# A cross-interaction tower on one core: GpSimd's gathers regrouped, half buffers for VectorE's small products, and form 0 by load for the last three pairs

### Which function is being tuned?

```python
e = jnp.stack([tbl_0[ids[:, 0]], ..., tbl_31[ids[:, 31]]], axis=1)   # 512 x 32 x 16
x0 = e
xk = x0
for W in (W0, W1, W2):              # (32, 32, 64), (32, 64, 64), (32, 64, 64)
    xk = relu(einsum('bmd,bhd,mhk->bkd', x0, xk, W))
    outs.append(sum(xk, axis=2))
h = concatenate([*outs, dense_ctx], axis=1)          # 512 x 208
h = maximum(h @ W_top1 + b_top1, 0.0)                # 208 x 512
h = maximum(h @ W_top2 + b_top2, 0.0)                # 512 x 256
y = h @ W_top3                                       # 256 x 1
```

### Which lines change?

Before, GpSimd gathers 18 groups, waits for the first selection, and then gathers groups of 4 with waits for VectorE's units being used. After, it gathers 8 once form 0 of layer 1 is selected for the first pair, 18 for the second and 4 for the third, and then 8 after each stage's products. Units 0 to 11 of VectorE, those of the pairs of 16 samples and the first two of layer 2, get six half buffers in the place of three whole ones. Layer 1 of pairs 6 and 7 (the seventh and the eighth) gets its form 0 by load, as the ninth had it; all loads go through one buffer. In stage (1, 7) GpSimd does six of the eight products and not four. ScalarE's order is another for the last pairs, and layer 0's sums for pairs 6 and 7 pass from ScalarE to VectorE.

```diff
@@ -34,6 +34,8 @@
 
 NV = 3
 NZP = 3
+
+SMALL = 12
 R0_SLOTS, R1_SLOTS = 3, 3
 GATHERED = 4
 
@@ -53,7 +55,9 @@
 
 LAYERS = [_stage for _stage in STAGES if _stage[0] > 0]
 LAYERS.remove((2, 0))
-SELECTED = [_stage for _stage in LAYERS if _stage[0] == 1 and _stage[1] < NP - 1]
+
+LOADED = 6
+SELECTED = [_stage for _stage in LAYERS if _stage[0] == 1 and _stage[1] < LOADED]
 BY_LOAD = [_stage for _stage in LAYERS if _stage not in SELECTED]
 
 HALVES = 3
@@ -61,7 +65,7 @@
 
 def pool_chunks(n, p):
 
-    few = {(1, 0): 0, (1, 1): 0, (2, 0): 0, (1, 2): 2, (2, 5): 4, (2, 6): 6, (2, 7): 6, (2, 8): 4}
+    few = {(1, 0): 0, (1, 1): 0, (2, 0): 0, (1, 2): 2, (2, 5): 4, (1, 7): 6, (2, 6): 6, (2, 7): 6, (2, 8): 4}
     return few.get((n, p), 4 if n == 1 else 2)
 
 
...
@@ -259,6 +260,13 @@
         def x0_rows(p, t):
             return x0_dram[p, t, 0:ROWS * columns(p)].rearrange("(r c) -> r c", r=ROWS)
 
+        def z_unit(unit, p):
+
+            if unit < SMALL:
+                slot, half = divmod(unit % (2 * NV), 2)
+                return z_vector[:, slot, :, :, half * C // 2:half * C // 2 + columns(p)]
+            return z_vector[:, unit % NV, :, :, 0:columns(p)]
+
         def result_of(n, p):
 
             return result[1] if (n, p) == (2, NP - 1) else result[n]
@@ -379,23 +387,15 @@
             first = GATHERS_BEFORE[4] + 2
             gather(0, first)
 
-            pool.wait_ge(selected, SELECTED.index((1, 0)) + 1)
-            for unit in ((1, 0, 0), (1, 0, 1), (0, 1, 0), (1, 1, 0), (1, 1, 2), (2, 0, 0), (2, 0, 1)):
-                gather(first, first + 4)
-                first += 4
-                if unit == (0, 1, 0):
-                    pool.wait_ge(selected, SELECTED.index((1, 1)) + 1)
-                pool.wait_ge(z_vector_used, VECTOR_AT[unit] + 1)
-            gather(first, first + 2)
-            first += 2
-            gather(first, first + 6)
-            first += 6
+            for p, count in enumerate((8, 18, 4)):
+                pool.wait_ge(selected, SELECTED.index((1, p)) + 1)
+                gather(first, first + count)
+                first += count
             for n, p in STAGES:
                 if pool_units(n, p):
                     products(n, p)
-                    gathers = 4 if (n, p) == (2, 1) else 8
-                    gather(first, first + gathers)
-                    first += gathers
+                    gather(first, first + 8)
+                    first += 8
 
         @block.scalar
         def _(act):
@@ -436,20 +436,21 @@
                         elif (n + 1, p - 1) in SELECTED:
                             act.wait_ge(selected, SELECTED.index((n + 1, p - 1)) + 1)
                         for t in range(2):
-                            if n == 1 and p > 1:
-                                act.wait_ge(xj0_loaded[t], 16 * (p - 1))
+                            if (n + 1, p - 1) in BY_LOAD:
+                                act.wait_ge(xj0_loaded[t], 16 * (BY_LOAD.index((n + 1, p - 1)) + 1))
                             act.wait_ge(xj1_loaded[n][t], 16 * p)
                 nc.scalar.activation(x_sb[n][:, 0:columns(p)], result_of(n, p)[:, 0:columns(p)], ACT.Relu
                                      ).then_inc(x_ready[n], 1)
 
-            def sum_d(n, p, copied):
+            def sum_d(n, p, first=0, end=None):
 
                 act.wait_ge(x_ready[n], p + 1)
-                for b in range(SAMPLES[p]):
+                for b in range(first, end or SAMPLES[p]):
                     rows = slice(D * b, D * b + D)
-                    done = nc.scalar.activation(copied[:, rows], x_sb[n][:, rows], ACT.Copy,
+                    done = nc.scalar.activation(x_sb[2][:, rows], x_sb[n][:, rows], ACT.Copy,
                                                 accum_out=d_sums[:, n, START[p] + b:START[p] + b + 1])
-                done.then_inc(x_summed[n], 1)
+                if end is None:
+                    done.then_inc(x_summed[n], 1)
 
             def load_xj1(n, p):
 
@@ -468,27 +469,22 @@
             def load_xj0(n, p):
 
                 act.wait_ge(x_ready[n - 1], p + 1)
-                if n == 1:
-                    act.wait_ge(z_square_used, NP)
-                elif p > 1:
-                    act.wait_ge(left0_copied, 2 * BY_LOAD.index((2, p - 1)) + 2)
+                load = BY_LOAD.index((n, p))
+                if load > 0:
+                    act.wait_ge(left0_copied, 2 * load)
                 for t in range(2):
                     rows = x_sb[n - 1][K * t:K * t + H, 0:columns(p)]
-                    home, loaded = (xj0_form, xj0_loaded) if n == 2 else (xj0_last, xj0_last_loaded)
-                    act.dma_start(home[:, t, 0:columns(p)], rows.unsqueeze(1).broadcast_to([H, DELTAS, columns(p)])
-                                  ).then_inc(loaded[t], 16)
+                    act.dma_start(xj0_form[:, t, 0:columns(p)],
+                                  rows.unsqueeze(1).broadcast_to([H, DELTAS, columns(p)])
+                                  ).then_inc(xj0_loaded[t], 16)
 
             def copy_xj0(n, p):
                 before = LAYERS[LAYERS.index((n, p)) - 1]
                 for t in range(2):
-                    if n == 2:
-                        act.wait_ge(xj0_loaded[t], 16 * p)
-                    else:
-                        act.wait_ge(xj0_last_loaded[t], 16)
+                    act.wait_ge(xj0_loaded[t], 16 * (BY_LOAD.index((n, p)) + 1))
 
                     act.wait_ge(z_vector_ready, 2 * VECTOR_AT[(*before, 1)] + 1 + t)
-                    home = xj0_form if n == 2 else xj0_last
-                    nc.scalar.activation(left[:, 0, t, 0:columns(p)], home[:, t, 0:columns(p)], ACT.Copy
+                    nc.scalar.activation(left[:, 0, t, 0:columns(p)], xj0_form[:, t, 0:columns(p)], ACT.Copy
                                          ).then_inc(left0_copied, 1)
 
             def top_block(n, t, pairs, ready):
@@ -533,7 +529,7 @@
             copy_h(0)
             relu(0, 0)
             load_xj1(1, 0)
-            for p in range(NP - 1):
+            for p in range(LOADED - 1):
                 if p < 2:
                     copy_xj1(1, p)
                 if p > 1:
@@ -544,26 +540,42 @@
                     load_xj0(2, p)
                     copy_xj1(2, p - 1)
                 relu(0, p + 1)
-                if p + 1 == NP - 1:
-                    load_xj0(1, p + 1)
                 load_xj1(1, p + 1)
-                if p + 1 == NP - 1:
-                    copy_xj0(1, p + 1)
                 if p > 1:
-                    sum_d(2, p - 2, x_sb[2])
+                    sum_d(2, p - 2)
                 if p == 1:
                     load_xj1(2, p)
                 if p > 0:
                     copy_xj1(1, p + 1)
-                    if p + 1 < NP - 1:
-                        if p > 1:
-                            act.wait_ge(x_summed[2], p - 1)
-                        sum_d(0, p + 1, x_sb[2])
-                        act.wait_ge(x_summed[0], p + 2)
+                    if p > 1:
+                        act.wait_ge(x_summed[2], p - 1)
+                    sum_d(0, p + 1)
+                    act.wait_ge(x_summed[0], p + 2)
                     relu(2, p - 1)
                 if p == 0:
                     relu(1, 0)
                 if p != 1:
+                    load_xj1(2, p)
+
+            for p in range(LOADED - 1, NP - 1):
+                copy_xj0(2, p - 1)
+                copy_h(p + 1)
+                relu(1, p)
+                copy_xj1(2, p - 1)
+                relu(0, p + 1)
+                load_xj0(1, p + 1)
+                load_xj1(1, p + 1)
+
+                sum_d(2, p - 2, 0, 8)
+                copy_xj0(1, p + 1)
+                load_xj0(2, p)
+                if p == NP - 3:
+
+                    load_xj1(2, p)
+                copy_xj1(1, p + 1)
+                sum_d(2, p - 2, 8)
+                relu(2, p - 1)
+                if p != NP - 3:
                     load_xj1(2, p)
 
             last = NP - 1
@@ -636,13 +648,14 @@
                     elif k == 0:
                         dve.wait_ge(left0_copied, 2 * BY_LOAD.index((n, p)) + t + 1)
 
-                if unit >= NV:
-                    dve.wait_ge(z_vector_used, unit - NV + 1)
+                buffers = 2 * NV if unit < SMALL else NV
+                if unit >= buffers:
+                    dve.wait_ge(z_vector_used, unit - buffers + 1)
                 if at_once(n, p, k):
                     for t in range(2):
                         inputs(t)
                     nc.vector.tensor_tensor(
-                        z_vector[:, unit % NV, :, 0:s1 - s0, 0:columns(p)],
+                        z_unit(unit, p)[:, :, 0:s1 - s0],
                         left[:, bank, :, 0:columns(p)].unsqueeze(2).broadcast_to([128, 2, s1 - s0, columns(p)]),
                         r_forms(q, p)[:, :, s0:s1], ALU.mult).then_inc(z_vector_ready, 2)
                     return
...
@@ -673,12 +686,12 @@
                         products(0, 1, 0)
```

(14 more changed lines are left out.)

### What did one profiled run look like?

One profiled execution on the slowest core, in us unless ns is written; L12 is line 12 of the kernel. 1 busy time (PEld: TensorE's weight loads), 2 busy tenths in 40 slices (PEclk: granted clock), 3 DMA queues, 4 the chain that ended last, 5 costly groups with the idle time before them and its releaser, 6 DMA issues.

```text
span 346.0 us, 4676 instructions
## 1 busy us (share of the span) xinstructions
PE 303.9 (88%) x1468; PEld 114.6 (33%) x1468; DVE 268.4 (78%) x122; ACT 143.6 (42%) x844; POOL 242.8 (70%) x160
## 2 busy tenths in 40 slices
PE   0095959784998899969999999999999999999996
PEld 0053525331334233223333333233333333333433
DVE  0024839949989999599999999999989899892302
ACT  1000111206617825552469456936781484213002
POOL 5773665668783978898888889889842998919000
PEclk9998978997899999989999999999999999999999
DMA  6386548959858937497759664955295611400000
GB/s 196 38 269 175 161 98 233 339 96 244 346 108 197 402 75 164 82 385 250 127 128 398 154 143 101 401 146 127 36 390 184 171 14 53 90 31 2 0 0 0
DMA packets 55088, 56.71 MB, mean 164 GB/s; under 512 B 37926, under 2 KB 42568, under 8 KB 51352
## 3 DMA queue, kind: packets, MB, share of 16 engines
q1 hardware_dynamic: 42088, 40.87, 36.0%
q10 hardware_dynamic: 8880, 14.49, 16.4%
q0 software_dynamic: 4096, 1.06, 4.1%
HBM read 41.46 MB, written 2.10 MB: 126 GB/s over the span
## 4 chain that ended last, share of the span: by engine, by line
PE 74%; issue 8%; DVE 8%; another core or an unknown queue 5%; DMA 2%; ACT 1%; POOL 1%; DVEq 0%; ACTq 0%
PE result L714 67%; DVE z_vector L644 4%; DVE z_vector L652 3%; PE left L764 2%; POOL gathered_rows L354 1%; PE result L788 1%; PE y_psum L788 1%; PE y_psum L794 1%; PE result L794 1%; DMA gathered_rows<-table,row_index 1%; PE left L853 1%; DMA ids_all<-ids 1%; DMA h_form<-x_rows 1%; PE left L875 1%
## 5 line engine op out<-in xcount | busy, mean ns | idle before, releaser
L714 PE MATMUL result<-z_vector,w_sb 128*64 128x512 f32 (+1 forms) x1080 | 218.6, 553 | 14.3 <-issue 8.0
L644 DVE TENSOR_TENSOR z_vector<-left,r_forms 128x4096 f32<-128x4096 f32 (+2 forms) x44 | 168.0, 3859 | 17.9 <-PE left L764 6.4
L354 POOL DMA_INDIRECT gathered_rows<-table,row_index x128 | 121.7, 951 | 49.3 <-issue 35.4
L370 POOL TENSOR_TENSOR z_pool<-r_forms,xj_forms 128x2048 f32<-128x2048 f32 (+1 forms) x27 | 120.5, 4486 | 24.5 <-DMA xj_forms<-x_sb 17.1
L714 PEld LDWEIGHTS result<-z_vector,w_sb 128*64 128x64 f32 x1080 | 78.4, 140 | 148.9 <-issue 127.6
L652 DVE TENSOR_TENSOR z_vector<-left,r_forms 128x2048 f32<-128x2048 f32 (+2 forms) x50 | 85.9, 1771 | 26.8 <-DMA r_forms<-x_rows 16.3
L450 ACT ACTIVATE x_sb<-x_sb 128x16 f32<-128x16 f32 x352 | 70.2, 203 | 11.2 <-issue 11.1
L450 ACT ACTIVATION_READ_ACCUMULATOR x_sb<-x_sb 128x1 f32 x352 | 66.7, 190 | 6.4 <-issue 6.4
L714 PE MATMUL result<-z_pool,w_sb 128*64 128x512 f32 (+1 forms) x216 | 48.1, 585 | 0.0
L442 ACT ACTIVATE x_sb<-result 128x512 f32<-128x512 f32 (+1 forms) x27 | 14.8, 549 | 77.5 <-PE result L714 39.1
L424 ACT ACTIVATE left<-xj_forms 128x512 f32<-128x512 f32 (+1 forms) x36 | 18.8, 544 | 30.6 <-DMA xj_forms<-x_sb 10.4
(11 more groups left out here) (43 smaller groups left out, 48.9 us busy)
## 6 DMA issues: line engine op xcount, KB each, us to landing
r_forms<-x_rows SPq DMA_DIRECT2D x28, 1024.0 KB
xj_forms<-x_sb ACTq DMA_DIRECT2D x28, 256.0 KB
r_forms<-x_rows SPq DMA_DIRECT2D x8, 512.0 KB
h_form<-x_rows SPq DMA_DIRECT2D x14, 256.0 KB
xj_form<-x_sb ACTq DMA_DIRECT2D x14, 256.0 KB
gathered_rows<-table,row_index POOLq DMA_INDIRECT x128
x_rows<-gathered_rows SPq DMA_DIRECT2D x28, 64.0 KB, 2.8
w_sb<-w ACTq DMA_DIRECT2D x1, 1024.0 KB, 5.1
```

What stands on the lines that cost most here:

```text
L354: nc.gpsimd.indirect_dma_start(gathered_rows[:, half % GATHERED, g], None, table, bass.IndirectOffsetOnAxis(ap=row_index[:, at:at + 1], ax ...
L370: nc.gpsimd.tensor_tensor(z_pool[:, unit % NZP, :, :, 0:columns(p)], r_forms(q, p)[:, :, s0:s1], xj1_forms[form_buffer(n, p)][:, :, 0:colu ...
L644: nc.vector.tensor_tensor(z_vector[:, unit % NV, :, 0:s1 - s0, 0:columns(p)], left[:, bank, :, 0:columns(p)].unsqueeze(2).broadcast_to([12 ...
L714: done = nc.tensor.matmul(result_of(n, p)[K * t:K * t + K, 0:columns(p)], weights, z[:, t, 0:columns(p)], start=first, stop=last)
```

### How fast was the old version?

| | |
|---|---|
| median of three runs | 354.77 us |
| profiled execution, its own time | 347.8 us |
| its span | 346.0 us |
| granted clock, mean | 0.97 |
| TensorE matmul busy | 303.9 us (88%) |
| VectorE busy | 268.4 us (78%) |
| GpSimd busy | 242.8 us (70%) |
| ScalarE busy | 143.6 us (42%) |
| longest wait of TensorE, for the first rows | 16.9 us |

### What happened to the run time?

The edit cost 2.2% of the run time.

The changed kernel takes 359.91 us in the median of ten runs (357.84 to 360.81), and the kernel before, measured beside it ten times, 354.89 us (348.87 to 356.23): 5.0 us more, 1.4%, by the medians. The comparison of undisturbed runs gives the ratio 1.0219, 95% interval 1.0157 to 1.0281. It is slower, outside the range that was forecast.

The account below looks back on a forecast made before the run. It took short dependent chains to bound the kernel up to about 150 us, then a nearly never idle TensorE; 5.0 + 3 + 2.3 = about 10 us, some 6.5 counted on, gave 348.3 us, range 344 to 353.5.

Parts of the forecast that it names:

- the 6.5 of the forecast: Whole kernel: the gain in us counted on, out of a full sum of about 10 us.
- The gathers hold up TensorE's work or its signals: Second and third pairs' layer 0: gathers taken as why the ReLUs start late, 5.39 us in the third pair.
- Eight gathers after the first selection let up to 5.0 us go: Second pair's layer 0: the gathers would end near 40.3, so its ReLU could come up to 5.0 us earlier.
- For the third pair a pause and the half buffers return 2 to 4 us: Third pair's start: 2 to 4 us back from VectorE's 2.35 us late first unit and TensorE's 4.67 us idle.
- The way to a slower kernel that I had named: Third pair: rows about 5 us later behind the pause, end at 357 us; chance of slower 0.09.
- Two selections go, 2.3 us: Late in the kernel, where TensorE is full: two selections fewer save 2.3 us of TensorE.
- whether VectorE would become the limit in the eighth pair: Eighth pair: VectorE, spared 2.28 us and given two short sums, would not become the limit.

### Why was the prediction wrong?

I forecast 348.3 us, faster; it became 359.91 us, slower by 5.0 us in the medians.

**The main cause.** The changed schedule gathers 18 groups in one row of 22.2 us. From about 11 us into the row until some 3 us after it TensorE's instructions start 0.70 us apart or a multiple of it, so that only seven matmuls start in the 13.6 us up to 72.25 us. Its signals are late as well: the second pair's layer 1 ended at 63.5 us by the matmul rows, but the ReLU and the product of VectorE that wait for it both started at 73.21 us. So everything in the third pair is late, its ReLU by 8.7 us between the two traces (82.62 and 73.89). The runs don't tell the slow matmuls' share of the loss from the late signals'. This schedule put alone into the kernel before gave 361.23 us, against 356.89 for the kernel before timed beside it; everything else of the change without it gave 356.61 against 356.89; and the changed kernel with the row cut by one pause of 6.7 us gave 351.96 us against 354.86. So with the row cut the change gains 2.9 us, and not the 6.5 of the forecast.

**"The gathers hold up TensorE's work or its signals": right, and both.** With the row of 18 cut to six, so that the gathers ended at 54.78 us and the DMA engines were full, TensorE kept its pace; with the row whole and the loads held back, so that the DMA engines were at 8%, it did not. In the kernel before it was the signal: the second pair's layer 0 ended at 41.72 us by the matmul rows, and its ReLU started at 46.74.

**"Eight gathers after the first selection let up to 5.0 us go": too much.** The ReLU came 1.98 us earlier, at 44.76 us. A row of eight, ended at 40.90, still slowed TensorE from 40.02 to 42.59 us; the matmuls of layer 0 themselves ended only at 44.7 us, and their signal was then on time.

**"For the third pair a pause and the half buffers return 2 to 4 us": the step that failed.** I counted the pauses that the schedule gains, at the selections, and not the ones that it loses. The old schedule had a wait after each four groups, and its rows in this part of the trace are of four or eight; the new one has 18 without a wait, right over the end of the second pair's layer 1 and the two units worked ahead. I saw these 18 only as rows that might come late. They did come 3.2 us later (the store at 55.94 and not at 52.69 us), but that wasn't the cost: with the row cut to its first six, layer 0 of the third pair started 12.8 us earlier, from rows that were stored no earlier. The cost was the slow issue and the late signals beside the row: in the place of 2 to 4 us gained, the third pair's ReLU came 8.7 us later. The way to a slower kernel that I had named, 357 us by late rows, thus had the wrong mechanism and too small a size.

**"Two selections go, 2.3 us": right in the trace, and spent at once.** I asked whether VectorE would become the limit in the eighth pair and not whether GpSimd would. TensorE waited 2.9 us for GpSimd's products; with GpSimd's share there put back from six products to four the kernel took 358.88 us, 1.0 less, or 3.0 less by the distance to the kernel before, timed beside each.

**The base.** The trace before was of a lucky execution, 347.8 us, with stalls of up to 5 us in this part, while the kernel's runs had a median of 354.77. The trace of the old schedule in the changed kernel, at 356.65 us, may show what is usual: a stop of TensorE of 10.16 us ahead of the third pair's selection, with gathers running up to 84.5 us and a ReLU that started over 12 us behind its matmuls. No trace of the kernel before at its median is there to tell. My sum took its stalls from the lucky trace and the total from the median.

**Where it sits.** In the slow stretch weight loads and matmuls alike start 0.70 us apart, and the wait in front of them is put down to "issue"; that memory is not what they wait for is argued from this and not shown. The Trainium skill, SBUF — State Buffer, section "SBUF: two separate sides", says that on the engine side only the port pair shared by GpSimd and VectorE makes contention, and that TensorE never waits on anyone there. No run here measures the ports; in the trace the gathers hold TensorE up all the same. Slow starts and late signals ended together: the usual pace was back at 72.95 us, and the semaphore's events that were due since 56.7 and 63.5 us stand in the trace at 73.03 and 73.19. One cause may lie behind both; the runs don't show it.

### What carries over to other kernels?

When GpSimd issues many indirect gathers beside a busy TensorE, keep their rows short, some eight at a time, with a pause between: 6.7 us was enough here, while with 1.4 us between two rows of eight TensorE still stopped for 10.16 us. Look for matmuls that come singly with "issue" before them, and for a ReLU or a product that starts long after the matmuls that it waits for. When a schedule of waits is changed, write down the longest stretch without a wait before and after, and not only the waits that are new. And before a sum is taken from a trace, hold its own time against the other runs: here it was 7 us under the median, perhaps for want of a stall of the very kind in question.

### What was not expected of the hardware?

- A row of gathers slows TensorE's issue to one instruction per 0.70 us (most gaps are of 0.68 to 0.74 or of 1.38 to 1.41 us). In the five kernels run with the row of 18 unbroken it began some 11 us into the row, and it ended 3 to 4 us behind the last gather. Rows of eight left from nothing to some 3 us of it.
- The same rows delay TensorE's signals, and shorter rows do so too. In the changed kernel the second pair's layer 1 was signalled 9.7 us after its last matmul; in the kernel before, beside eight gathers, that pair's layer 0 was signalled 5.0 us after; in the changed kernel with the old schedule, beside two rows of eight, the third pair's layer 0 over 12 us after.
- The slow issue doesn't depend on the other traffic: the DMA engines were at 100% in the changed kernel and at 8% where the loads were held, and the stretch began at the same time within 1 us.
- The clock fell with it: in the changed kernel the granted clock was 0.50 from 64 to 76 us, the 1.2 GHz level, after TensorE had been nearly idle, and the 27 matmuls that followed took 5.82 us, where 16 at the full 2.4 GHz level take 1.95.
- Why the slow stretch shows only after some 11 us is open. The Trainium skill, TensorE: Matmul & The Clock Gate, the table of specifications at its head, gives the engine a queue of 64 instructions. A sequencer slowed from early in the row would be hidden while such a queue drains; no run here tests this. What in the gathers holds the issue up is open too.
